# Attention scores and exps in groups of three heads instead of tiles of four

### What is the reference?

```python
# layer 0
qkv = einsum('oc,bchw->bohw', w_qkv, x)
q, k, v = split(qkv, 3, axis=1)            # each reshaped to (b, 8, 32, 4096)
scores = einsum('bhdi,bhdj->bhij', q, k) / sqrt(32)
attn = softmax(scores, axis=-1)
out = einsum('bhij,bhdj->bhdi', attn, v)
x = einsum('oc,bchw->bohw', w_proj, out) + x
# layer 1
g_x = maxpool2(conv1x1(x, g_w, g_b)); phi_x = maxpool2(conv1x1(x[:, 64:], phi_w, phi_b))
theta_x = conv1x1(x[:, :64], theta_w, theta_b)
y = softmax(theta_x^T phi_x) g_x
x = batchnorm(conv1x1(y, W_w, W_b)) + x
```

### Which lines change?

Heads are counted through tile borders as units u = 4 x tile + head, and scores and exps go by groups of U = 3 units. The six banks are two areas of three; group k uses area k % 2, and its scores wait for the exp of group k - 2. One exp covers 1536 columns. After each group of scores TensorE does the values of the next tile whose last group has had its exp, so that three of four groups are followed by values. Values, adds and the GpSimd DMAs wait for groups_through(tile) exps. The points at which ScalarE copies out move by a little (O_AT, L_AT are in tiles now). Layer 1 keeps its buffers.

```diff
-NBUF = 3
-LAG = 2
+U = 3
+GROUPS = -(-NC * JT * G // U)
-O_AT, L_AT = 3, 9
+O_AT, L_AT = 2, 6
+def groups_through(n):
+    return (G * n + G - 1) // U + 1
...
-                                def scores(c, j):
-                                    cs = slice(c * CH, (c + 1) * CH)
-                                    for n, (kp, qp) in enumerate(TERMS):
-                                        for h in range(G):
+                                def scores(k):
+                                    units = range(k * U, min((k + 1) * U, NC * JT * G))
+                                    for m, (kp, qp) in enumerate(TERMS):
+                                        for u in units:
+                                            c, j, h = u // (JT * G), u // G % JT, u % G
                                             rows = slice(h * D, (h + 1) * D)
-                                            dst = buf[(2 * (c * JT + j) + h // 2) % NBUF]
-                                            last = nc.tensor.matmul(dst[:, (h % 2) * CH:(h % 2 + 1) * CH],
+                                            last = nc.tensor.matmul(bank[k % 2][:, u % U * CH:(u % U + 1) * CH],
                                                                     K[rows, kp, j * 128:(j + 1) * 128],
-                                                                    Q[rows, qp, cs], start=(n == 0), stop=(n == 2))
+                                                                    Q[rows, qp, c * CH:(c + 1) * CH],
+                                                                    start=(m == 0), stop=(m == 2))
                                     last.then_inc(s_ready, 1)
...
-                                for n in range(LAG):
-                                    if n:
-                                        pe.wait_ge(s_exp, 2 * n - 1)
-                                    scores(0, n)
-                                for n in range(NC * JT + max(ACC_AFTER) - JT + 1):
-                                    c, i = divmod(n, JT)
-                                    if n + LAG < NC * JT:
-                                        pe.wait_ge(s_exp, 2 * (n + LAG) - 1)
-                                        scores(*divmod(n + LAG, JT))
-                                    if n < NC * JT:
-                                        values(c, i, n + LAG >= NC * JT)
-                                    if n >= JT and i + JT in ACC_AFTER:
-                                        flush(c - 1, ACC_AFTER.index(i + JT))
+                                scores(0)
+                                done = 0
+                                for k in range(GROUPS + 1):
+                                    if k + 1 < GROUPS:
+                                        if k:
+                                            pe.wait_ge(s_exp, k)
+                                        scores(k + 1)
+                                    else:
+                                        pe.wait_ge(s_exp, k)
+                                    if done < NC * JT and groups_through(done) <= k:
+                                        c, i = divmod(done, JT)
+                                        values(c, i, False)
+                                        if c and i + JT in ACC_AFTER:
+                                            flush(c - 1, ACC_AFTER.index(i + JT))
+                                        done += 1
+                                for i in range(len(FLUSH)):
+                                    flush(NC - 1, i)
...
+                                    act.wait_ge(s_ready, k + 1)
+                                    units = min(U, NC * JT * G - k * U)
+                                    for n in range(k * U // G, (k * U + units - 1) // G + 1):
+                                        if n >= RING and (n * G) // U == k:
                                             slot_free(n - RING)
-                                        r = n % RING * G + 2 * pair
-                                        s3 = buf[(2 * n + pair) % NBUF].rearrange("p (u n) -> p u n", n=CH)
-                                        nc.scalar.activation(P[:, r:r + 2, :], s3, ACT.Exp, scale=SCORE).then_inc(s_exp, 1)
+                                    r = k * U % (RING * G)
+                                    s3 = bank[k % 2][:, 0:units * CH].rearrange("p (u n) -> p u n", n=CH)
+                                    nc.scalar.activation(P[:, r:r + units, :], s3, ACT.Exp, scale=SCORE).then_inc(s_exp, 1)
```

More of the change, by code:

```diff
@@ L87, in conv_seq @@
         bank = [scores6[:, i * 3 * CH:(i + 1) * 3 * CH] for i in range(2)]
-        buf = [scores6[:, i * 2 * CH:(i + 1) * 2 * CH] for i in range(NBUF)]
         psOL = root.enter_context(nc.psum_tensor("psOL", [128, 2 * CH], F32))
@@ L381, in values @@
                                     if waits:
-                                        pe.wait_ge(s_exp, c * 2 * JT + 2 * j + 2)
+                                        pe.wait_ge(s_exp, groups_through(c * JT + j))
                                     if j == 0 and c:
@@ L439, in slot_free @@
                                         act.wait_ge(s_add, c * ADDS + adds_through(j))
[L441 to L450, removed]
-                                            slot_free(n - RING)
-                                        r = n % RING * G + 2 * pair
-                                        s3 = buf[(2 * n + pair) % NBUF].rearrange("p (u n) -> p u n", n=CH)
-                                        nc.scalar.activation(P[:, r:r + 2, :], s3, ACT.Exp, scale=SCORE).then_inc(s_exp, 1)
-                                for c in range(NC):
-                                    chunk(c)
+                                for k in range(GROUPS):
+                                    c, o = divmod(k * U // G, JT)
+                                    if o == O_AT and c and k * U % G < U:
+                                        output_out(c - 1)
+                                    if o == L_AT and c and k * U % G < U:
+                                        sums_out(c - 1)
+                                    act.wait_ge(s_ready, k + 1)
+                                    units = min(U, NC * JT * G - k * U)
+                                    for n in range(k * U // G, (k * U + units - 1) // G + 1):
+                                        if n >= RING and (n * G) // U == k:
+                                            slot_free(n - RING)
+                                    r = k * U % (RING * G)
+                                    s3 = bank[k % 2][:, 0:units * CH].rearrange("p (u n) -> p u n", n=CH)
+                                    nc.scalar.activation(P[:, r:r + units, :], s3, ACT.Exp, scale=SCORE).then_inc(s_exp, 1)
                                 output_out(NC - 1)
@@ L465, in chunk @@
                                         j = SUM_V[2 * n + 1] if n < 2 else SUM_V[n + 2]
-                                        dve.wait_ge(s_exp, c * 2 * JT + 2 * j + 2)
+                                        dve.wait_ge(s_exp, groups_through(c * JT + j))
                                         r = (c * JT + j) % RING * G
@@ L491, in _ @@
                                     for i, j in enumerate(SUM_D):
-                                        pool.wait_ge(s_exp, c * 2 * JT + 2 * j + 2)
+                                        pool.wait_ge(s_exp, groups_through(c * JT + j))
                                         r = (c * JT + j) % RING * G
@@ L892, in layer1 @@
                     NE = len(SZ)
-                    buf4 = buf + [psOL[:, :]]
+                    buf4 = [scores6[:, i * 2 * CH:(i + 1) * 2 * CH] for i in range(3)] + [psOL[:, :]]
                     HALF = JT // 2
```

### Where does the old version spend its time?

The page is one execution under the profiler, slowest core; times in us unless marked ns, Lnnn a source line. Parts: engine busy times, 40 slices in busy tenths (PEclk is TensorE's granted clock), DMA queues, the critical chain, the costliest instruction groups (busy, mean ns, idle before and its releaser), DMA issues. The chain is left out here.

```text
span 2867.0 us, 56005 instructions
## 1 busy us (share of the span) xinstructions
PE 2579.9 (90%) x23898; PEld 720.4 (25%) x23898; DVE 2148.8 (75%) x1382; ACT 2347.1 (82%) x2554; POOL 188.6 (7%) x332
## 2 busy tenths in 40 slices
PE   7999999988999999688979999999899999996889
PEld 4111111141111111233441111111411111112334
DVE  3888888857888888577538888888478888885865
ACT  4999999959999999328449999999499999993374
POOL 0000000000000000001000000000000000000110
PEclk9999999999999999999989999999999999999999
DMA  2444444414444444301114444444044444443011
GB/s 79 89 104 98 96 104 97 101 28 89 89 104 95 99 104 95 98 14 45 40 64 104 89 104 99 95 104 103 18 89 103 91 104 95 99 103 94 10 45 44
DMA packets 52404, 238.33 MB, mean 83 GB/s; under 512 B 13408, under 2 KB 14496, under 8 KB 27168
## 3 DMA queue, kind: packets, MB, share of 16 engines
q0 software_dynamic: 27648, 201.34, 32.1%
q1 hardware_dynamic: 24480, 33.16, 3.4%
HBM read 22.88 MB, written 8.68 MB: 11 GB/s over the span
## 5 line engine op out<-in xcount | busy, mean ns | idle before, releaser
L454 ACT ACTIVATE P<-scores 128x1024 f32<-128x1024 f32 x2048 | 1986.1, 1023 | 52.3 <-PE scores L375 34.7
L479 DVE TENSOR_TENSOR acc<-acc,P 128x2048 f32<-128x2048 f32 x704 | 1568.3, 2285 | 190.1 <-ACT P L454 190.1
L387 PE MATMUL psOL<-P,V 128*32 128x512 f32 x8192 | 1091.2, 605 | 0.8 <-ACT P L454 0.8
L375 PE MATMUL scores<-Q,K 32*128 32x512 f16 x12288 | 847.5, 378 | 160.7 <-ACT P L454 32.4
L375 PEld LDWEIGHTS scores<-Q,K 32*128 32x128 f16 x12288 | 227.2, 92 | 1193.6 <-ACT P L454 1070.0
L479 DVE TENSOR_TENSOR acc<-P 128x2048 f32<-128x2048 f32 x64 | 146.7, 2293 | 200.2 <-ACT P L454 191.2
L387 PEld LDWEIGHTS psOL<-P,V 128*32 128x32 f32 x8192 | 161.6, 108 | 438.2 <-issue 420.7
L504 POOL DMA_DIRECT2D acc<-P x160 | 137.7, 861 | 1324.9 <-ACT P L454 1197.7
L259 PE MATMUL scores<-X,wq_sb 128*128 128x512 f32 x256 | 128.8, 634 | 42.1 <-DMA X<-in_x 29.6
L1029 DVE SCALAR_TENSOR_TENSOR Pl<-O,Ph 128x1536 f16<-128x1536 f32 (+1 forms) x48 | 75.9, 1581 | 65.2 <-ACT Ph L1002 62.9
L995 ACT ACTIVATE O<-scores 128x1536 f32<-128x1536 f32 (+1 forms) x48 | 62.4, 1301 | 71.0 <-PE scores L930 71.0
(11 more groups left out here) (106 smaller groups left out, 1328.2 us busy)
## 6 DMA issues: line engine op xcount, KB each, us to landing
acc<-P POOLq DMA_DIRECT2D x192, 1024.0 KB, 7.0
X<-in_x SPq DMA_DIRECT2D x16, 512.0 KB, 7.3
R<-att_inv SPq DMA_DIRECT2D x32, 256.0 KB
out<-res SPq DMA_DIRECT2D x32, 256.0 KB, 2.1
R<-pool_inv SPq DMA_DIRECT2D x2, 2048.0 KB, 7.0
TB<-TA SPq DMA_DIRECT2D x2, 512.0 KB, 4.6
wq_sb<-in_w_qkv SPq DMA_DIRECT2D x1, 768.0 KB, 4.3
Ls<-L SPq DMA_DIRECT2D x32, 8.0 KB
```

Of the source, the lines that this page charges most:

```text
L375: last = nc.tensor.matmul(dst[:, (h % 2) * CH:(h % 2 + 1) * CH], K[rows, kp, j * 128:(j + 1) * 128], Q[rows, qp, cs], start=(n == 0), stop ...
L387: last = nc.tensor.matmul(psO[h * D:(h + 1) * D, :], V[:, j, h * D:(h + 1) * D], P[:, r + h, :], start=(j == 0), stop=(j == JT - 1))
L454: nc.scalar.activation(P[:, r:r + 2, :], s3, ACT.Exp, scale=SCORE).then_inc(s_exp, 1)
L479: nc.vector.tensor_tensor(acc[:, sum_of(n)], old, new, ALU.add).then_inc(s_add, 1)
```

### How fast was the old version?

| | |
|---|---|
| median of 3 runs | 2872.38 us (2869.79 to 2873.29) |
| profiled execution, its time / span | 2868.65 / 2867.0 us |
| PE (TensorE matmul) busy | 2579.9 us, 90% |
| PEld (weight load) busy | 720.4 us, 25% |
| ACT (ScalarE) busy | 2347.1 us, 82% |
| DVE (VectorE) busy | 2148.8 us, 75% |
| mean granted TensorE clock | 0.988 of full speed |

### What did the forecast say?

The prediction took TensorE to replace ScalarE as the bound of the attention stage: +44 us from 6.0 us per three tiles and about +16 us from flushes bring the time to about 2932 us, range 2840 to 3000.

### Did it help?

Slower: a run takes 2.8% more time than it did.

The changed kernel takes 2949.78 us (median, 2948.11 to 2951.58) against 2871.09 us before: a ratio of 1.0275, 95% interval 1.0257 to 1.0293, so 79 us slower. The profiled execution has a span of 2949.9 us against 2867.0 us.

A forecast was written before the change was run, and what follows sets the result against it.

The forecast's parts named there:

- Three heads cost TensorE what four cost: Attention scores on TensorE: a batch of three heads still needs three rounds, 0.76 us until the values start, as with four.
- TensorE takes over as the bound: Attention stage: three tiles need four score batches instead of three, 6.22 us of TensorE against 5.87 us today; slower 0.75.
- ScalarE set the pace before, at 0.978 us an exp: Attention before the change: exps of 1024 columns end to end on ScalarE, 1.96 us a tile, 5.87 us per three tiles.
- Longer exps are worth 98 us to ScalarE: Four exps of 1536 columns take 5.58 us instead of 5.87 us: 0.29 us per three tiles, 98 us over 341 triples.
- 6.0 us per three tiles, +44 us: Steady attention tiles: TensorE's 6.22 us taken as 6.0 us, +0.13 us per three tiles, times 341.
- as allowed for: TensorE in attention: recorded matmul ends include their drain, so unwaited scores may follow values some 0.1 us sooner.
- the batch without values: Fourth score batch per three tiles on TensorE: with only two areas it must wait for its exp; no separate size given.
- Flushes without slack, +16 us: The 96 flushes of about 1 us fall on bounding TensorE; today's slack hides part of them: about 16 us more.

### Why the kernel became slower, and where the prediction held and failed

Main cause: TensorE became the bound, so the time saved on the exps brought nothing, and a new wait fell on it. Each chunk's first values wait for ScalarE's copy of the output, which stands behind an exp of 1.45 us: TensorE stood still for it 28 times, 41.3 us in all, and at four of these borders its granted clock fell to about 0.5, the level of 1.2 GHz, behind the wait. By an estimate from values and flush there (1.93 us instead of 1.06 us, 1.85 us instead of 1.04 us) that is some 7 us more. With the copy one tile earlier and nothing else changed, the kernel took 2897.56 us instead of 2949.78 us: 52 of the 79 us. The kernel before was not run with an earlier copy, but in its trace the matmuls of the values stand still for 0.8 us in all, and none of it for the copy. Of the other 27 us, the longer steady tiles are 10 us (5.90 us per three tiles against 5.87 us); some 17 us lie at the chunk borders and were not separated further.

The prediction, point by point:

- **Three heads cost TensorE what four cost: held.** Nine score matmuls take 0.82 us, twelve took 0.82 to 0.83 us. The Trainium skill says the same in "TensorE: Matmul & The Clock Gate", section "Why this matters for your kernels": matmuls of few rows gain from running side by side in different row groups, and one alone is no shorter. By that rule, the trace agrees: a group of three leaves a quarter of the array's rows idle, and three tiles need four batches instead of three.
- **TensorE takes over as the bound: held.** TensorE was busy 17.69 of 17.69 us over nine tiles. With one of three score terms left out of the changed kernel, the exps stood end to end at 1.347 us and the time fell from 2949.78 to 2841.45 us.
- **ScalarE set the pace before, at 0.978 us an exp: wrong.** That was the mean of two times from start to start, 0.92 and 1.04 us. Every second exp waited for scores that waited for the exp before the last: exp, scores and two handovers make the 1.96 us of a tile, a closed loop between the two engines. With one score term left out of the kernel before, an exp took 0.917 us and the time fell from 2870.94 to 2750.14 us.
- **Longer exps are worth 98 us to ScalarE: mis-sized.** Freed of TensorE, six exps of 1024 columns take 6 x 0.917 = 5.50 us and four of 1536 take 4 x 1.347 = 5.39 us, or 4 x 1.333 = 5.33 us where none of them is held up. That is 0.11 to 0.17 us per three tiles, 38 to 58 us in 341 groups of three tiles. The predicted 0.29 us was the difference of 5.87 us, of which 0.37 us were the loop's and not the exps' cost, and 5.58 us, which priced an exp of 1536 columns at 1.395 us. The Trainium skill, "ScalarE: Activation LUTs", section "What ACT_TABLE_LOAD costs", puts an activation with immediate scale and bias at 186 ns + 0.833 ns a column and the overlap of neighbours at about 93 ns. By these figures the estimate is 946 and 1372 ns, or 0.19 us per three tiles; the times measured here from start to start, 917 and 1333 to 1347 ns, are 2% to 3% shorter and give somewhat less gain.
- **6.0 us per three tiles, +44 us: mis-sized.** It measured 5.90 us, +10 us. Scores did follow values 0.07 us before the values' recorded end, as allowed for. But the batch without values did not have to wait for its exp: it cost 0.65 us, and three pairs of scores and values 1.75 us each.
- **Flushes without slack, +16 us: the reason was wrong.** Cutting them to a quarter of their columns gave back 53 us in the changed kernel, 44 us in the kernel before and, once the copy was moved, 42 us in the changed kernel (2897.56 to 2855.13 us). The slack of TensorE in the kernel before had hidden nothing that can be seen of them.
- **The copy of the output was not in the sum.** It is the 52 us above. That the total came near, 2932 us against 2949.78 us, is partly luck: steady tiles were priced 34 us too dear, and this wait was missing.

### What carries over to other kernels?

When small matmuls share the array, price a batch by its rounds and not by its matmuls (nine took the 0.82 us of twelve here): batches that do not fill the array can move the bound to TensorE although the count is unchanged. When batches get longer on an in-order engine, look again at every small copy that stands between them; a copy that another engine waits for may need a new place. A flush or wait that looks dear in the changed kernel proves nothing until the same cut has been made in the kernel before.

### What did the runs show that was not expected?

A closed loop between two engines can hide in a trace that shows no idle time: in the kernel before, ScalarE's rows are end to end, and only the alternating pitch (0.92 and 1.04 us) and the experiment betray 0.12 us of waiting per tile. The recorded length of an exp was no measure of its cost here either. Without the waits, the exps of 1024 columns had a longer mean (page, part 5, of the kernel before without one score term) than the 1023 ns of the full kernel, at a shorter pitch:

```profile
L454 ACT ACTIVATE P<-scores 128x1024 f32<-128x1024 f32 x2048 | 1890.0, 1097 | 30.6 <-PE scores L375 23.0
```

1097 ns recorded, 917 ns from start to start.

With less work on TensorE, the grouped kernel was also not the better one: with two score terms it took 2841.45 us and the kernel before 2750.14 us, although the former's steady stretch is shorter (5.39 against 5.50 us per three tiles). Its chunk borders cost more than that saves. It still copied the output late, so this does not price the longer exps alone; the pair with the early copy was not run.
